# Norm copies and noise moved to GpSimd, and a norm chain on whole rows by halves in PSUM

### Which function is being tuned?

```python
h = jnp.maximum(_layernorm(x, axis=-1), 0.0)          # x: (64, 128, 1024)
# graph layer, n = 1024 nodes, 64 x 128 features each
x_avg = xs.mean(axis=1)                                # mean of h over the 64 batches
x_norm = x_avg / jnp.maximum(jnp.linalg.norm(x_avg, axis=-1, keepdims=True), 1e-12)
sim = (x_norm @ x_norm.T + 1.0) * 0.5                  # 1024 x 1024
adj = (sim + gumbel[:, 0] > 1.0 - sim + gumbel[:, 1])
...                                                    # adj -> weights W, degrees dinv
Wn = dinv[:, None] * W * dinv[None, :]
out = jnp.einsum('sd,sbt->dbt', Wn, xw) + bias         # xw: h times a 128 x 128 weight
return x + transpose(out)
```

### What does the change do?

The copy of `affine` into `norms`, once a group, goes from VectorE to GpSimd. All eight noise differences are made on GpSimd, after the last addition to `share`; the addition of group 14 goes from GpSimd to VectorE. The norms, which were summed into eight columns, refined there and spread over rows by matmuls, are now computed on whole rows: a matmul with `ones` puts the squared norm of every node on all partitions, and max, square root, reciprocal, one refinement step and the product are done on 128 x 512 halves, most operands in PSUM.

```diff
@@ gpsimd
+            def note(g, parity):
+                pool.wait_ge(affine_ready, g + 1)
+                pool.tensor_copy(norms[:, ds(g, 1)], affine[:, parity:parity + 1]).then_inc(norms_ready, 1)
...
                     normalise(j, k)
+                    note(j * RING + k, k % 2)
                     sum_first(j, k)
...
-            sum_first(STEPS - 1, RING - 2)
-            for c in NOISE_POOL:
-                make_noise(pool, c, noise_pool)
+            pool.wait_ge(share_summed, B // G + 1)
+            for c in range(S):
+                make_noise(c)
@@ scalar
-            act.wait_ge(total_ready, 1)
-            for half in (slice(0, H), slice(H, N)):
+            for n, half in enumerate(HALVES):
+                act.wait_ge(total_ready, n + 1)
                 act.activation(avg_sq[:, half], total[:, half], ACT.Square,
                                scale=1.0 / (B * H_SCALE)).then_inc(avg_sq_ready, 1)
-            act.activation(avg[:], total[:], ACT.Copy, scale=1.0 / (B * H_SCALE)).then_inc(avg_ready, 1)
-            act.wait_ge(col_v_ready, 1)
-            act.activation(col_sqrt[:], col_v[:], ACT.Sqrt).then_inc(col_sqrt_ready, 1)
+            for n, half in enumerate(HALVES):
+                act.wait_ge(norm_sq_ready, n + 1)
+                act.activation(norm[:, half], ps[:, SQUARED, half], ACT.Sqrt).then_inc(norm_ready, 1)
+            for n, half in enumerate(HALVES):
+                act.wait_ge(guess_ready, n + 1)
+                act.activation(guess_sq[:, half], guess[:, half], ACT.Square).then_inc(guess_sq_ready, 1)
+            for n, half in enumerate(HALVES):
+                act.wait_ge(feats_ready, n + 1)
+                act.copy(feats_hi[:, half], ps[:, FEATS, half]).then_inc(feats_hi_ready, 1)
@@ vector
-                    if q == G - 1 and not first:
-                        note(g - 1, (k - 1) % 2)
...
             invert(B // G - 1)
-            note(B // G - 1, 1)
+            dve.wait_ge(h1_ready, B - 2 * G + 1)
+            dve.wait_ge(share_summed, B // G - 2)
+            dve.tensor_tensor(share[:], share[:], x1[:, RING - 2, 0], ALU.add).then_inc(share_summed, 1)
+            dve.wait_ge(affine_ready, B // G)
...
-            dve.tensor_tensor(total[:], ps[:, SUM], share[:], ALU.add).then_inc(total_ready, 1)
-            make_noise(dve, 1, noise_dve)
-            make_noise(dve, 3, noise_dve)
-            (columns: max, refine, wide, noise 5, feats_hi, feats, feats_lo)
+            for half in HALVES:
+                dve.tensor_tensor(total[:, half], ps[:, SUM, half], share[:, half], ALU.add).then_inc(total_ready, 1)
+            for n, half in enumerate(HALVES):
+                dve.wait_ge(norm_summed, n + 1)
+                dve.tensor_scalar(ps[:, SQUARED, half], ps[:, NORMS, half], NORM_MIN ** 2, None,
+                                  ALU.max).then_inc(norm_sq_ready, 1)
+            for n, half in enumerate(HALVES):
+                dve.wait_ge(norm_ready, n + 1)
+                dve.reciprocal(guess[:, half], norm[:, half]).then_inc(guess_ready, 1)
+            for n, half in enumerate(HALVES):
+                ...
+                dve.scalar_tensor_tensor(out=ps[:, NORMS, half], in0=guess_sq[:, half], scalar=-0.5,
+                                         in1=ps[:, SQUARED, half], op0=ALU.mult, op1=ALU.mult).then_inc(excess_ready, 1)
+            for n, half in enumerate(HALVES):
+                ...
+                dve.scalar_tensor_tensor(out=ps[:, SQUARED, half], in0=ps[:, NORMS, half], scalar=1.5,
+                                         in1=guess[:, half], op0=ALU.add, op1=ALU.mult).then_inc(inv_norm_ready, 1)
+            for n, half in enumerate(HALVES):
+                ...
+                dve.scalar_tensor_tensor(out=ps[:, FEATS, half], in0=total[:, half], scalar=1.0 / (B * H_SCALE),
+                                         in1=ps[:, SQUARED, half], op0=ALU.mult, op1=ALU.mult).then_inc(feats_ready, 1)
+            for n, half in enumerate(HALVES):
+                ...
+                dve.tensor_tensor(feats_lo[:, half], ps[:, FEATS, half], feats_hi[:, half].bitcast(F32),
+                                  ALU.subtract).then_inc(feats_lo_ready, 1)
@@ tensor
-            (16 one-column matmuls avg_sq x ones, and spread(0): 16 matmuls wide x ident)
+            for n, half in enumerate(HALVES):
+                pe.wait_ge(avg_sq_ready, n + 1)
+                pe.matmul(ps[:, NORMS, half], ones[:], avg_sq[:, half], start=True, stop=True).then_inc(norm_summed, 1)
```

More of the change, by code:

```diff
@@ L159, in gnn_program @@
         zeros = place(q + 8 * ROW, "zeros", [P, H], F32)
-        avg = place(q + 8 * ROW, "avg", [P, N], F32)
-        avg_sq = place(q + 9 * ROW, "avg_sq", [P, N], F32)
-        feats = place(q + 10 * ROW, "feats", [P, N], F32)
+        avg_sq = place(q + 8 * ROW, "avg_sq", [P, N], F32)
         feats_hi = place(q + 9 * ROW, "feats_hi", [P, N], F32R)
-        feats_lo = place(q + 11 * ROW, "feats_lo", [P, N], F32R)
-        wide = [place(q + row * ROW, f"wide{row}", [P, S, P], F32) for row in (11, 14)]
+        norm = place(q + 10 * ROW, "norm", [P, N], F32)
+        guess = place(q + 11 * ROW, "guess", [P, N], F32)
+        feats_lo = place(q + 13 * ROW, "feats_lo", [P, N], F32R)
+        guess_sq = place(q + 14 * ROW, "guess_sq", [P, N], F32)
+        wide = place(q + 14 * ROW, "wide", [P, S, P], F32)
         nmask = place(q + 8 * ROW, "nmask", [P, S, N], BF16)
@@ L176, in gnn_program @@
         ps = ctx.enter_context(nc.psum_tensor("ps", [P, 4, N], F32))
-        SUM, COLS, ROWS, Y = 0, 1, 2, 3
+        SUM, NORMS, SQUARED, FEATS = 0, 1, 2, 3
+        ROWS, Y = 2, 3
+        HALVES = (slice(0, H), slice(H, N))
         def bank(k):
@@ L201, in gnn_program @@
         pairs_in = [sem(f"pairs_in{c}") for c in range(S)]
-        noise_pool = sem("noise_pool")
-        noise_dve = sem("noise_dve")
+        noise_ready = sem("noise_ready")
         halves_ready = sem("halves_ready")
@@ L217, in gnn_program @@
         total_ready = sem("total_ready")
-        avg_ready = sem("avg_ready")
         avg_sq_ready = sem("avg_sq_ready")
-        sumsq_done = sem("sumsq_done")
         col_v_ready = sem("col_v_ready")
@@ L227, in gnn_program @@
         feats_ready = sem("feats_ready")
+        feats_lo_ready = sem("feats_lo_ready")
+        norm_summed = sem("norm_summed")
+        norm_sq_ready = sem("norm_sq_ready")
+        norm_ready = sem("norm_ready")
+        guess_ready = sem("guess_ready")
+        guess_sq_ready = sem("guess_sq_ready")
+        excess_ready = sem("excess_ready")
+        inv_norm_ready = sem("inv_norm_ready")
         sim_done = sem("sim_done")
@@ L277, in gumbel_of @@
                 "p (n k) -> p n k", k=2)
[L280 to L286, removed]
         def right_part(i, part):
@@ L419, in _, with make_noise @@
                 normalise(STEPS - 1, k)
+                note((STEPS - 1) * RING + k, k % 2)
                 if k < RING - 2:
                     sum_first(STEPS - 1, k)
-            sum_first(STEPS - 1, RING - 2)
-            for c in NOISE_POOL:
-                make_noise(pool, c, noise_pool)
+            def make_noise(c):
+                pool.wait_ge(pairs_in[c], 16)
+                pool.tensor_tensor(noise[:, c], gumbel_of(c)[:, :, 1], gumbel_of(c)[:, :, 0],
+                                   ALU.subtract).then_inc(noise_ready, 1)
+            pool.wait_ge(share_summed, B // G + 1)
+            for c in range(S):
+                make_noise(c)
             def low_h(b, parity):
@@ L430, in low_h @@
                 pool.tensor_tensor(h_lo[:, parity], h[:], h_hi[:, parity], ALU.subtract).then_inc(h_lo_ready, 1)
-            pool.wait_ge(noise_dve, 1)
+            pool.wait_ge(noise_ready, 2)
             low_h(0, 0)
@@ L554, in _ @@
             act.wait_ge(norms_ready, B // G)
-            act.wait_ge(noise_pool, 1)
+            act.wait_ge(noise_ready, 1)
             high_fixed(0)
+            act.wait_ge(noise_ready, 2)
             high_fixed(1)
@@ L574, in _ @@
             high_right(LAST - 1, 1)
-            act.wait_ge(col_v_ready, 2)
+            act.wait_ge(col_v_ready, 1)
             act.activation(col_sqrt[:], col_v[:], ACT.Sqrt).then_inc(col_sqrt_ready, 1)
@@ L590, in _ @@
             high_left(0, P4, 0)
-            act.wait_ge(row_done, 4)
+            act.wait_ge(row_done, 1)
             act.activation(dinv_row[:], ps[:, ROWS], ACT.Copy, scale=unscale[:, 0:1]).then_inc(dinv_row_ready, 1)
@@ L658, in invert @@
                 dve.reciprocal(inv0[:], stdev[:]).then_inc(inv0_ready, 1)
[L660 to L664, removed]
             def statistics(j, k, first=False):
@@ L724, in _ @@
-            dve.wait_ge(feats_ready, 1)
-            dve.wait_ge(feats_hi_ready, 2)
-            dve.tensor_tensor(feats_lo[:], feats[:], feats_hi[:].bitcast(F32), ALU.subtract).then_inc(feats_ready, 1)
+            for half in HALVES:
[4 more added lines that the diff above has]
```

(49 more changed lines are left out.)

### What does the profiler show before the change?

How to read it: one execution, slowest core, us unless ns; L and a number is a source line. 1 busy time by engine, 2 the same in 40 slices (tenths; PEclk the granted TensorE clock), 3 DMA queues, 4 the chain that set the end, 5 groups by cost and what they waited for, 6 DMA issues and landing times.

```text
span 904.9 us, 14056 instructions
## 1 busy us (share of the span) xinstructions
PE 817.8 (90%) x4706; PEld 420.6 (46%) x4706; DVE 749.8 (83%) x1032; ACT 434.3 (48%) x567; POOL 268.3 (30%) x237
## 2 busy tenths in 40 slices
PE   2988857952699999999999999999999999999997
PEld 0333336420355555555555555555555555555553
DVE  5999977898588888888878888888888878888885
ACT  2777732543444444554454444445544554444441
POOL 2656562171122222223223222222223222222220
PEclk7899979995899999999999999999999999999999
DMA  8799980000022222233223222222233233222212
GB/s 360 267 333 332 366 340 1 1 0 0 1 94 94 94 94 94 95 115 119 93 104 122 104 93 94 93 93 95 100 120 107 93 117 116 95 93 94 93 47 93
DMA packets 28777, 109.98 MB, mean 122 GB/s; under 512 B 2864, under 2 KB 2992, under 8 KB 27696
## 3 DMA queue, kind: packets, MB, share of 16 engines
q1 hardware_dynamic: 28720, 109.13, 32.8%
HBM read 75.56 MB, written 33.55 MB: 121 GB/s over the span
## 4 chain that ended last, share of the span: by engine, by line
PE 75%; DVE 18%; issue 4%; ACT 1%; DMA 1%; POOL 1%; SPq 0%; DVEq 0%; ACTq 0%
PE ps L1089 63%; DVE halves L675 4%; PE ps L1066 3%; PE ps L1067 3%; PE ps L1068 3%; DVE halves L671 2%; DVE norms L663 2%; DVE products L753 2%; DVE edges L759 2%; PE ps L1010 1%; DMA bias_sb<-in_L_gnn_bias_dram 1%; DVE right_lo L872 1%; PE ps L1002 1%; DVE square L746 1%; DVE share L701 1%
## 5 line engine op out<-in xcount | busy, mean ns | idle before, releaser
L1089 PE MATMUL ps<-right_hi,left 128*128 128x512 f16 x1792 | 437.6, 381 | 25.5 <-issue 19.1
L430 POOL TENSOR_TENSOR h_lo<-h,h_hi 128x1024 f16<-128x1024 f32 x64 | 169.9, 2655 | 504.4 <-ACT h_hi L511 504.4
L1089 PEld LDWEIGHTS ps<-right_hi,left 128*128 128x128 f16 x1792 | 173.0, 98 | 226.4 <-issue 23.8
L1089 PE MATMUL ps<-right_lo,left 128*128 128x512 f16 x896 | 230.7, 380 | 0.0
L534 ACT CAST left<-z 128x512 f16<-128x512 f32 x224 | 129.8, 617 | 200.5 <-DVE z L827 108.1
L840 DVE TENSOR_TENSOR left<-z,left 128x512 f16<-128x512 f32 x224 | 148.2, 685 | 21.7 <-ACT left L534 21.6
L865 DVE SCALAR_TENSOR_TENSOR result<-result,bias_sb,x 128x1024 f32<-128x1024 f32 (+1 forms) x65 | 138.1, 2125 | 0.1
L1089 PEld LDWEIGHTS ps<-right_lo,left 128*128 128x128 f16 x896 | 87.9, 98 | 106.4 <-issue 1.3
L507 ACT ACTIVATE h<-x,norms 128x1024 f32<-128x1024 f32 x64 | 79.3, 1239 | 96.7 <-POOL h_lo L430 96.7
L969 PE MATMUL ps<-x,ident 128*128 128x512 f32 x188 | 86.8, 614 | 23.6 <-ACT x L471 23.6
L1066 PE MATMUL ps<-w_hi,h_hi 128*128 128x128 f16 x512 | 90.1, 220 | 5.8 <-POOL h_lo L430 5.8
(11 more groups left out here) (122 smaller groups left out, 650.0 us busy)
## 6 DMA issues: line engine op xcount, KB each, us to landing
x<-in_x_dram SPq DMA_DIRECT2D x32, 1024.0 KB, 7.2
x<-in_x_dram SPq DMA_DIRECT2D x64, 512.0 KB, 3.7
out_dram<-result SPq DMA_DIRECT2D x63, 512.0 KB, 2.9
x<-in_L_gnn_gumbel_dram SPq DMA_DIRECT2D x6, 1024.0 KB, 10.2
pairs<-in_L_gnn_gumbel_dram SPq DMA_DIRECT2D x2, 1024.0 KB, 9.7
out_dram<-result SPq DMA_DIRECT2D x2, 256.0 KB, 2.3
w_in<-in_adj_dram SPq DMA_DIRECT2D x1, 64.0 KB, 6.5
bias_sb<-in_L_gnn_bias_dram SPq DMA_DIRECT2D x1, 0.5 KB, 6.9
```

What stands on the lines that cost most here:

```text
L430: pool.tensor_tensor(h_lo[:, parity], h[:], h_hi[:, parity], ALU.subtract).then_inc(h_lo_ready, 1)
L1089: mm = pe.matmul(bank(BANK[k]), left[:, parity, k, left_part, i * P:i * P + P], half_[:, i, RIGHT[k]], start=(k in OPENS and n == 0 and i ...
```

### What were the times without the change?

| what | us |
|---|---|
| time, median of 3 runs | 906.6 (906.41 to 909.43) |
| the profiled execution: its time | 906.97 |
| the profiled execution: its span | 904.9 |
| steady group, from one `var_eps` to the next on GpSimd (88.50 to 94.98) | 6.48 |
| 20 to 100: VectorE busy, of 80.00 | 80.00 |
| 20 to 100: DMA share, GB/s | 0.91, 317 |
| 100 to 118: DMA share, GB/s | 1.00, 399 |
| last `affine` ready on GpSimd | 115.74 |
| last summing matmul on TensorE ends | 121.81 |
| `total` starts | 128.44 |
| second half of `feats_hi` ends | 140.72 |
| `feats_lo` ends | 145.01 |
| last similarity matmul ends | 154.44 |

### What was expected?

The prediction took gapless VectorE to bound the statistics, then the ring through GpSimd once the copy left. Its terms, -9 - 6.5 + 3.5 = -12 us, gave 894.5 us, between 887 and 902.5.

### What happened to the run time?

New time over old: 0.9844, so faster.

The changed kernel takes 893.08 us (892.36 to 893.87, 4 runs) against 906.5 us (906.4 to 909.43) for the kernel before: ratio 0.9844, 95% interval 0.9822 to 0.9867. The profiled execution took 892.36 us, with a span of 890.4 us in place of 904.9, 14.5 less.

A forecast was written before the change was run, and what follows sets the result against it.

The forecast's parts named there:

- the ring through GpSimd: Statistics groups: without the copy on VectorE this loop binds at about 5.75 us; 13 groups gain 0.7 us each, about 9.
- the end of the statistics: Unblocked, VectorE's work ends near 119.6, so TensorE's last sum at 121.8 starts the total, about 6.5 us earlier than 128.44.
- the new norm chain: From the start of the total to the last similarity: 28.3 us against 26.0, with matmuls ending 11 us after the high part.
- a little more: Similarity matmuls: unsized addition to the 28.3 us if TensorE's clock has fallen in the idle time.
- The 4.3 us: Norm chain: assumed cost per half of the reciprocals of 512 columns, taken from a range of 3.3 to 6.4 us.
- loses 2 to 5 us: Norm chain: 28.3 us against 26.0, with a little more if TensorE's clock has fallen, counted as 2 to 5 us lost.
- done just in time: GpSimd after the statistics: noise and the first low parts should be finished just when needed; no size given.
- what was to make the kernel slower, up to 910 us: Slower case: reciprocals 6.4 us a half and waiting for noise, similarities at half clock, groups near 6.3 us; slower: 0.06.
- -9 - 6.5 + 3.5 = -12 us: Whole kernel: statistics groups gain 9, the end of the statistics 6.5, the norm chain loses 3.5.

### Why was the prediction nearly right, and where it was not?

The kernel was forecast at 894.5 us and took 893.08. The main cause is one small instruction. In the kernel before, VectorE's copy of eight columns of norms met GpSimd's 2.36 us addition in each group and took 1.41 us. With that copy put back on VectorE, the last of the 16 behind the additions, and everything else changed, the kernel took 903.5 us; with the copy on VectorE one element earlier, where it misses the addition, it took 0.12 us each and the kernel 893.25; and the kernel before with nothing changed but this copy took 893.3 us, the whole gain.

- That VectorE bound the statistics by this copy, and that the ring through GpSimd (its scale and shift, the first Relu on ScalarE, its addition, and round again) would bind them next at about 5.75 us a group: right. The group went from 6.48 to 5.72 us, and the last scale and shift came 9.45 us earlier; 9 were forecast. VectorE has 6.2 us of idle time in the 80 us from 20 to 100 in which it had none.
- That the end of the statistics, free of the noise work, would be set by TensorE's last sums: right. The total starts 5.3 us after the last scale and shift in place of 12.7, so 7.4 us were won there and 6.5 forecast. With the noise started earlier the total started 3.5 us later and the kernel took 898.22 us. But the prediction laid all of the stretching at the noise, and that was misread: the last copy, 2.31 us from 115.77, ran beside GpSimd's addition of group 14 (115.69 to 118.04), and the noise began only at 118.01. With the copy alone changed the distance was 9.3 us, so 3.4 us came with the last copy's going and 4.0 from the rest. The addition that was moved to VectorE delayed the last scale and shift by 0.9 us, since GpSimd's small step beside it took 1.11 us in place of 0.20; TensorE's last sum, which sets the start of the total, ended only 0.2 us later than with the copy alone changed (111.45 and 111.24).
- That the new norm chain would take 28.3 us from the start of the total to the last similarity: right as a sum (28.34), and that by luck, as two terms were wrong and cancel. The high part was ready 15.0 us after the total started, not 17, since the reciprocals took 3.32 us a half, not 4.3. TensorE, idle for 11.65 us, began the similarities at half clock (granted clock 0.50), and the 48 matmuls took 13.3 us, not 11; the prediction had left this at "a little more". The 4.3 us agrees with an estimate from the Trainium skill, VectorE: DVE Perf Modes, section "First, the fixed hardware budget", which gives reciprocal a repeat count of 8; taken as 8 passes, 512 columns at the 0.96 GHz that the page states are 4.27 us. The trace has 3.32 us, and the trace decides.
- That this chain, with its two long reciprocals, loses 2 to 5 us: right as a difference between the two kernels (28.34 against 26.00), wrong in its reason. It set the new chain in its new surroundings against the old chain in its old ones. With the old column chain put back and all noise left on GpSimd, the kernel took 896.1 us: the small steps on VectorE took 1.8 us each in place of 0.17, one noise difference each. Against that chain (31.4 us) the new one gains 3 us. A loss is there only against the old chain with the old placing of the noise (26.5 us with the copy alone changed, 28.3 now).
- That the noise on GpSimd would be done just in time: it was, and early. It ended at 125.3 us, and the comparisons that read it began at 131.8. Of what was to make the kernel slower, up to 910 us, only TensorE's half clock came: the reciprocals took 3.32 us and not 6.4, and a group 5.72 us and not 6.3.
- The sum was -9 - 6.5 + 3.5 = -12 us; the traces have -9.45 - 7.4 + 2.3 = -14.5, and the times -13.4. Each term came out on the same side, so the total is a little short. What the sum does not show is that the late noise and the new chain together bring next to nothing once the copy is gone: against the kernel with the copy alone changed, the total starts 2.9 us sooner and the chain takes 1.9 us longer. What is left, 1.1 us in the traces, is within the spread of the times (893.08 and 893.3 us). While the copy stayed on VectorE, its last one behind the additions, the same rest of the change did gain 4.1 us (903.5 against 907.61 us), so the gains of the parts do not add.

How dear the overlap is goes with the kind of operands. Stretched beside GpSimd's work were tensor_tensor with both inputs in SBUF (0.17 to 1.8 us on eight columns), the tensor_scalar copies and products from SBUF to SBUF (0.11 to 1.4 us on eight columns, 0.81 to 2.4 us on 1024) and the additions to share, with two inputs in SBUF (1.2 to 2.9 us each). Not stretched were the statistics, the reciprocals (3.30 and 3.34 us beside the noise, where the noise kept 1.90 us) and the operations with one input in PSUM. The Trainium skill, SBUF — State Buffer, section "Who interferes with whom", says that a VectorE instruction with two SBUF inputs, or in a two-port mode, and a GpSimd instruction that reads SBUF exclude each other for their whole length, and that one with a single SBUF input outside those modes does not; the durations in all these rows agree. In which mode the copies and products ran, no row shows.

One thing is not settled: what it would bring to keep TensorE at full clock. In the kernel before, 40 of the similarity matmuls took 9.38 us at a granted clock of 1.00; by that, 48 would take 11.3 us (an estimate), and the half clock costs about 2 us of the 13.30. The norm chain of before does not escape it: with the copy alone changed, the 48 took 13.11 us. Ten extra matmuls in the idle time kept the granted clock at 1.00 up to the similarities, but after 3.07 us without work it was 0.53 in the first 3.6 us of them, and they took 12.77 us in place of 13.30.

### What carries over to other kernels?

Look for small VectorE operations whose duration is far above that of their neighbours of the same size (here 1.41 us for eight columns beside 0.17): here they marked a meeting with GpSimd. Moving the copy into a gap of GpSimd's, with the engine unchanged, gave the time of the whole change (893.25 us). Before costing a new chain, cost the old one in the new surroundings too, since a move of other work changes both. And run the smallest part alone first: here it gave 893.3 us, and the rest of a long change added nothing that could be measured.

### What did the runs show of the hardware that was not expected?

- VectorE's reciprocal took 3.32 us for 512 fp32 columns and 0.204 us for eight: (3320 - 204) / 504 = 6.2 ns a column, six times the 1.03 ns of a tensor_tensor (1.22 us for 1024 columns, 0.17 for eight).
- The meeting costs the other side too: GpSimd's step on four columns took 1.11 us beside VectorE's 1.22 us addition.
- Back-to-back noise on GpSimd did not shut VectorE out. Of four small VectorE steps each ended with a noise difference, one after the other (1.71 to 1.82 us each in place of 0.17), and the noise kept its 1.89 us.
- With the ten extra matmuls, TensorE's granted clock still stood at 1.00 during 3.0 us without work and at 0.53 in the 3.6 us of work that followed, so here the fall showed after the gap and not in it. Without them, in an idle time of 11.65 us, it was already 0.50 from 118 to 122 us, before the work began at 126.60.
